# An attention kernel: the output gate moved from GpSimd to VectorE, the last two heads transposed by TensorE, loads and stores in halves and quarters

## The chip, the cores and the metric

The kernel runs on one core of a Trainium2 chip. The core has five engines with queues of their own: TensorE (PE in the profile, its weight loads PEld), VectorE (DVE), ScalarE (ACT), GpSimd (POOL) and SyncE (SP), which here only issues DMAs. The engines meet at semaphores. The metric is device time in microseconds (us) of one launch; smaller is better.

## The reference

Input x is 8 sequences (batches) of 512 tokens with 256 features. What is computed, cut to what matters:

```python
xn = layernorm(x)
q  = rmsnorm(xn @ q_a_w.T) @ q_b_w.T            # 16 heads, 128 + 64 (rotary) columns
c, k_rope = split(xn @ kv_a_w.T)                # latent of 64, rotary part of 64
kv = rmsnorm(c) @ kv_b_w.T                      # per head: keys 128, values 128
scores = (q_nope @ k_nope.T + rope(q_rope) @ rope(k_rope).T) * SCALING
attn = softmax(causal(scores)); s = (attn @ v) @ o_w.T
h = gelu(xe @ w1 + b1); g = silu(h @ w2 + b2)   # 8 experts, each 64 tokens of a batch
out = x + s * g
```

All is float32. The kernel keeps that accuracy by splitting factors into a high and a low part, so one product is three matmuls (high by high, high by low, low by high).

## The kernel before

A first stage (`front`, until about 226 us of the profiled span) normalises the tokens, folds weights and computes the experts' output, which goes to `z_scratch` in device memory. The second stage (`attend`) is what the change touches. It is a loop over steps that every engine runs in its own code: 64 steps a batch, 512 in all, and 19 more at the end. A step is one head and one tile t of 128 query rows; t = 0 to 3 sees 128, 256, 384 and 512 keys. Head h has the steps 4h to 4h + 3. What else is done at a step is set by constants (line 49 to 65) and by a list of timed jobs (`timed`, L742 to L753), which is sorted by step; jobs share three PSUM banks in turn.

The work of one tile, in order of time:

- TensorE makes the scores in one of two score banks (L1131 for t = 0, L1069 with `keyt`, `qt` for the others). It waits until VectorE has emptied that bank two steps before (`s_scores_free`, L1127).
- VectorE adds the mask, scales and finds the row maximum (L1027, `probs` and `neg_max`); that frees the bank. ScalarE takes the exponential with its row sums (L968), a step later.
- The probabilities of a head lie in ten blocks of 128 by 128. ScalarE scales them to float16, the high part (L977), and VectorE makes the low part as the remainder (L1055), each in two pieces of 768 and 512 columns. SyncE has both parts transposed by DMA (L857 high, L860 low) into `turned`.
- TensorE multiplies them with the latents, 13 steps after the head's first score (`MIX`, L1160, 30 matmuls). VectorE divides by the sums (`mixed`, L1044). Every second head, TensorE transposes `mixed` of a pair (job `mixedT`, L1111), ScalarE and VectorE make its parts `mt_h` (L956) and `mt_l` (L1000), and four steps later TensorE projects the pair into two output banks (L1069 with `wo_h`, `wo_l`, twelve matmuls).
- Beside this the queries of the heads to come are made (L1101), copied (L950), rotated by GpSimd (L795, L796, L801), transposed (L1107) and split (L953, L954, L998), and the latents of the next batch.

Once a batch comes the gate: SyncE loads a batch of z into `gate` (L869) at head 8 of its own order, ScalarE takes tanh(z/2) into `aside` at step 44 (L981), GpSimd adds one (L918) and multiplies with z (L920) at step 46 of its own order. At head 14 SyncE loads x into `aside` (L875). In steps 17 and 18 of the next batch VectorE multiplies the projected output with `gate` (L1062), GpSimd adds x (L926), and at head 5 SyncE stores the result (L864). At head 10 SyncE loads the tokens of the batch after the next (L847). Each of these DMAs moves 512 KB (the tokens twice as much in two).

Every engine works in the order of its code, so an instruction that waits holds up all behind it.

Of the kernel before, what the change touches and what calls it, by code (L numbers as in the profile page):

```python
# [29 lines left out]
P = 128  # L30
# [33 lines left out]
TANH_STEP, GATE_STEP, OUT_STEPS = 44, 46, (17, 18)  # L64
STORE_HEAD, GATE_HEAD, TOKENS_HEAD, RESIDUAL_HEAD = 5, 8, 10, 14
# [581 lines left out]
def attend(nc, own, bank, keep, xt_dram, z_dram, x, cos_t, sin_t, out):  # L647
# [56 lines left out]
    s_raised = sem("tanh_plus_one_ready")  # L704
# [38 lines left out]
    for b in range(BATCH):  # L743
# [9 lines left out]
        timed += [(UNITS * b + 2 * TILES * j + MIXED_TURN, ("mixedT", b, j)) for j in range(PAIRS)]  # L753
    timed.sort(key=lambda job: job[0])
# [10 lines left out]
    HEAD_COUNT = BATCH * HEADS  # L765
# [67 lines left out]
    with nc.Block() as block:  # L833

        @block.sync
        def _(sp):
# [6 lines left out]
            def load_tokens(b):  # L843

                sp.wait_ge(s_work, number["latent", b - 1, TILES - 1] + 1)
                for part in range(2):
                    sp.dma_start(fp(xs[:, part, :, :]), xt_dram[:, part, :, b * SEQ:(b + 1) * SEQ]).then_inc(s_xs, 16)  # L847

            load_tokens(1)
            sp.wait_ge(keep["s_zst"], 32 * EXPERTS)  # L850
            for b in range(BATCH):
                rows = slice(b * SEQ, (b + 1) * SEQ)
                for h in range(HEADS):
                    n = HEADS * b + h
                    sp.wait_ge(s_mix, n + 1)
                    sp.wait_ge(s_hi, 2 * (n + 1))
                    sp.dma_start_transpose(turned[:, h % 4, 0:SPAN, :], split[:, h % 2, 0, :]) \  # L857
                        .then_inc(s_hi_turned[h % 2], 16)
                    sp.wait_ge(s_lo, 4 + 2 * (n + 1))
                    sp.dma_start_transpose(turned[:, h % 4, SPAN:2 * SPAN, :], split[:, h % 2, 1, :]) \  # L860
                        .then_inc(s_lo_turned[h % 2], 16)
                    if h == STORE_HEAD and b > 0:
                        sp.wait_ge(s_result, 2 * b)
                        sp.dma_start(out[(b - 1) * SEQ:b * SEQ, :].rearrange("(t p) d -> p t d", p=P), gate[:, :, :]) \  # L864
                            .then_inc(s_stored, 16)
                    if h == GATE_HEAD:
                        if b > 0:
                            sp.wait_ge(s_stored, 16 * b)
                        sp.dma_start(gate[:, :, :], z_dram[rows, :].rearrange("(t p) d -> p t d", p=P)) \  # L869
                            .then_inc(s_gate, 16)  # L870
                    if h == TOKENS_HEAD and b + 2 < BATCH:
                        load_tokens(b + 2)
                    if h == RESIDUAL_HEAD:
                        sp.wait_ge(s_gated, b + 1)
                        sp.dma_start(aside[:, :, :], x[rows, :].rearrange("(t p) d -> p t d", p=P)) \  # L875
                            .then_inc(s_residual, 16)
            sp.wait_ge(s_result, 2 * BATCH)
            sp.dma_start(out[(BATCH - 1) * SEQ:BATCH * SEQ, :].rearrange("(t p) d -> p t d", p=P), gate[:, :, :]) \
                .then_inc(s_stored, 16)
            sp.wait_ge(s_xs, 32 * BATCH)  # L880
            sp.wait_ge(s_stored, 16 * BATCH)

        @block.gpsimd
        def _(pool):
# [22 lines left out]
            for s in range(STEPS):  # L907
# [288 lines left out]
```

## Time and profile before

| | us |
|---|---|
| median of 3 runs | 1014.58 (1013.52 to 1014.89) |
| the profiled execution's own time | 1014.1 |
| its span, first to last instruction | 1012.3 |

| engine | busy us | share of the span |
|---|---|---|
| TensorE | 951.5 | 94% |
| VectorE | 861.0 | 85% |
| ScalarE | 776.9 | 77% |
| GpSimd | 595.3 | 59% |

The span and the execution's own time differ by 1.8 us, which lie around the first and last instruction. Busy shares are means over two stages and an ending that have different limits, so the rows further down come from single stretches. A matmul's end is modelled in the trace: in a row of matmuls the starts tell the pace, and the last one seems to last about 0.1 to 0.2 us longer than it holds up the next.

### The profile page before, as it was taken

Reading aid. Unit: us, or ns where it says so; the run is one execution under the profiler, and the core shown is the slowest. Engines: PE = TensorE matmul, PEld = TensorE weight load, DVE = VectorE, ACT = ScalarE, POOL = GpSimd, SP = SyncE. Lnnn points to the kernel's source line nnn. Section 1 sums busy time; section 2 is a strip of 40 time slices with the busy share of each in tenths; the row PEclk is TensorE's granted clock in tenths of the full one; section 3 lists DMA queues with packets and bytes.
Section 4 is the critical chain, followed back from the end, with each engine's and each line's share of the span. In section 5 each row is a group of like instructions: output and inputs, shape, how many; then the busy total and the mean of one; then the engine's idle time right before and its main releaser. Section 6 shows DMA issues by size and latency. Waiting matters only on the chain.

```text
span 1012.3 us, 26198 instructions
## 1 busy us (share of the span) xinstructions
PE 951.5 (94%) x9079; PEld 852.9 (84%) x9079; DVE 861.0 (85%) x2298; ACT 776.9 (77%) x2207; POOL 595.3 (59%) x761
## 2 busy tenths in 40 slices
PE   5999999987899999999999999999999999999985
PEld 4888888875798899898889888998988898888874
DVE  6978787755789989989899989899898999899983
ACT  3444445433989899988989898999889898988981
POOL 3323243212787579749866976797488659766320
PEclk9999999997999999999999999999999999999997
DMA  9685747302467767976798677688857886877894
GB/s 311 198 240 171 230 155 212 122 25 70 70 112 145 165 119 129 178 139 107 149 167 141 124 143 167 120 134 174 146 105 138 172 145 127 138 116 141 148 159 99
DMA packets 405170, 148.12 MB, mean 146 GB/s; under 512 B 347312, under 2 KB 398896, under 8 KB 405040
## 3 DMA queue, kind: packets, MB, share of 16 engines
q1 hardware_dynamic: 404128, 146.06, 69.6%
q8 instruction: 73, 1.20, 0.5%
q14 instruction: 57, 0.47, 0.2%
q10 hardware_dynamic: 912, 0.39, 0.1%
HBM read 45.75 MB, written 16.78 MB: 62 GB/s over the span
## 4 chain that ended last, share of the span: by engine, by line
PE 65%; DVE 6%; issue 2%; ACT 1%; POOL 1%; DMA 1%; SPq 0%; DVEq 0%; POOLq 0%
PE bank L1069 31%; PE bank L1101 13%; PE bank L1160 11%; PE bank L1107 5%; DVE split L1055 3%; PE bank L1131 3%; PE bank L1111 2%; DVE probs L1027 1%; DMA turned<-split 1%; PE bank L1087 0%; ACT probs L968 0%; PE bank L1089 0%; PE bank L1090 0%; POOL q_tok L801 0%; POOL q_turn L795 0%
## 5 line engine op out<-in xcount | busy, mean ns | idle before, releaser
L968 ACT ACTIVATE probs<-probs,neg_max 128x128 f32<-128x128 f32 (+3 forms) x512 | 292.4, 571 | 26.1 <-DVE neg_max L1027 24.5
L1027 DVE CUSTOM_DVE_ANT_0 probs<-bank,mask 128x128 f32<-128x128 f32 (+3 forms) x512 | 248.6, 486 | 66.2 <-PE bank L1069 56.6
L1055 DVE SCALAR_TENSOR_TENSOR split<-probs,split 128x768 f16<-128x768 f32 (+1 forms) x256 | 262.4, 1025 | 0.6 <-ACT split L977 0.6
L795 POOL TENSOR_TENSOR q_turn<-q_tok,cos 128x256 f32<-128x256 f32 x124 | 112.7, 909 | 147.9 <-ACT q_tok L950 132.3
L977 ACT ACTIVATE split<-probs 128x768 f16<-128x768 f32 (+1 forms) x256 | 190.3, 744 | 0.0
L1069 PE MATMUL bank<-keyt_h,qt_h 128*128 128x256 f32 (+2 forms) x384 | 146.4, 381 | 21.5 <-DVE neg_max L1027 19.3
L1160 PE MATMUL bank<-lat,turned 128*128 128x64 f16 x3840 | 134.4, 193 | 5.5 <-issue 5.5
L801 POOL TENSOR_TENSOR q_tok<-q_turn 128x256 f32<-128x256 f32 x124 | 124.8, 1007 | 9.7
L1069 PE MATMUL bank<-keyt_h,qt_l 128*128 128x256 f32 (+2 forms) x384 | 129.5, 337 | 0.0
L1160 PEld LDWEIGHTS bank<-lat,turned 128*128 128x128 f16 x3840 | 119.4, 98 | 11.9 <-issue 4.2
L1069 PE MATMUL bank<-keyt_l,qt_h 128*128 128x256 f32 (+2 forms) x384 | 129.2, 336 | 0.0
L453 ACT ACTIVATE gelu<-bank,b1t 128x512 f32<-128x512 f32 x64 | 44.2, 690 | 107.6 <-PE bank L624 106.6
L365 POOL TENSOR_TENSOR w_l<-w_in,w_h 128x256 fp32r<-128x256 f32 x64 | 51.0, 801 | 104.2 <-ACT w_h L405 104.2
L1069 PEld LDWEIGHTS bank<-keyt_h,qt_h 128*128 128x128 f32 x384 | 72.2, 188 | 38.2 <-DVE neg_max L1027 32.1
L968 ACT ACTIVATION_READ_ACCUMULATOR probs<-probs,neg_max 128x1 f32 x512 | 103.5, 202 | 0.0
L1101 PE MATMUL bank<-wq_l,qlt_h 128*128 128x512 f32 x256 | 102.2, 399 | 0.0
L1101 PE MATMUL bank<-wq_h,qlt_h 128*128 128x512 f32 x256 | 102.1, 399 | 0.0
L950 ACT COPY q_tok<-bank 128x512 f32<-128x512 f32 x128 | 76.0, 593 | 32.8 <-PE bank L1101 31.9
L796 POOL TENSOR_TENSOR q_turn<-q_tok,sin 128x256 f32<-128x256 f32 x124 | 100.1, 808 | 0.0
L1069 PE MATMUL bank<-wo_h,mt_h 128*128 128x256 f32 x256 | 78.3, 306 | 1.4 <-DVE mt_l L1000 1.4
L1107 PEld LDWEIGHTS bank<-ident,q_tok 128*128 128x128 f32 x512 | 63.7, 141 | 17.7 <-ACT q_tok L950 1.3
L1069 PEld LDWEIGHTS bank<-keyt_l,qt_h 128*128 128x128 f32 x384 | 72.7, 189 | 5.7
(132 smaller groups left out, 2551.6 us busy)
## 6 DMA issues: line engine op xcount, KB each, us to landing
w_in<-in_L_ffn_w SPq DMA_DIRECT2D x16, 1024.0 KB, 7.5
xs<-xt_scratch SPq DMA_DIRECT2D x16, 512.0 KB, 5.0
x_in<-in_L_attn_hidden_states SPq DMA_DIRECT2D x8, 512.0 KB, 5.0
xt_scratch<-xt_h SPq DMA_DIRECT2D x8, 512.0 KB, 5.5
xt_scratch<-xt_l SPq DMA_DIRECT2D x8, 512.0 KB, 6.4
z_scratch<-z SPq DMA_DIRECT2D x16, 256.0 KB, 3.6
turned<-split SPq DMA_TRANSPOSE x256, 3.5
gate<-z_scratch SPq DMA_DIRECT2D x8, 512.0 KB, 4.6
```

The lines of the kernel that those rows point to most:

```text
L795: engine.tensor_tensor(q_turn[:, 0], tok, cos[:, t, :].unsqueeze(1).to_broadcast([P, GH, ROPE]), ALU.mult)
L796: engine.tensor_tensor(q_turn[:, 1].rearrange("p h (a f) -> p h a f", a=2), tok.rearrange("p h (a f) -> p h a f", a=2)[:, :, ::-1, :], sin ...
L801: engine.tensor_tensor(tok, q_turn[:, 0], q_turn[:, 1], ALU.add).then_inc(s_qtok, 1)
L950: ins = act.copy(q_tok[:, g % 2, t, :, :], ps[:, :].rearrange("p (h f) -> p h f", h=GH))
L968: act.activation(span, span, ACT.Exp, scale=-1.0, bias=neg_max[:, t:t + 1], accum_out=sums[:, h % 2, t:t + 1]).then_inc(s_probs, 1)
L977: act.activation(split[:, h % 2, 0, cols], probs[:, h % 2, cols], ACT.Copy, scale=P_SCALE) \
L1027: dve.tensor_tensor_reduce(out=probs[:, h % 2, home(t)], in0=score_bank[s % 2][:, 0:N], in1=mask[:, SEQ - N:SEQ], scale=-SCALE, scalar=-NE ...
L1055: dve.scalar_tensor_tensor(split[:, h % 2, 1, cols], probs[:, h % 2, cols], P_SCALE, split[:, h % 2, 0, cols], ALU.mult, ALU.subtract).the ...
L1069: ins = pe.matmul(ps, a, w, start=(first and i == 0), stop=(last and i == 2))
L1101: ins = pe.matmul(ps[:, :], a, w, start=(i == 0), stop=(i == len(pairs) - 1))
L1107: ins = pe.transpose(ps[:, t * P:(t + 1) * P], q_tok[:, g % 2, t, j, :], ident[:, :])
L1160: ins = pe.matmul(mix_bank[:, t * KV_LORA:(t + 1) * KV_LORA], turned[:, h % 4, part * SPAN + START[t] + k, :], lat[:, row, of, :], start=( ...
```

## The change

Four edits, all in `attend`:

1. The gate. GpSimd's two instructions over 1024 columns go; VectorE makes (tanh + 1) * z in one instruction for each half of 512 columns, at steps 46 and 50.
2. The last two heads (126 and 127 of 128). Their probabilities are not split and transposed by DMA. A new job `probsT` has TensorE transpose them out of `probs` in three groups of 3, 3 and 4 blocks; ScalarE writes the high part from PSUM into `turned`, VectorE the low part.
3. The projection. Its twelve matmuls come in another order: first the eight that need `mt_h` alone, then the four that need `mt_l`.
4. SyncE's DMAs. Store, gate and x come in halves, the tokens in quarters, at heads of their own; the last batch's result is stored in two halves.

```diff
-TANH_STEP, GATE_STEP, OUT_STEPS = 44, 46, (17, 18)
-STORE_HEAD, GATE_HEAD, TOKENS_HEAD, RESIDUAL_HEAD = 5, 8, 10, 14
+TANH_STEP, GATE_STEPS, OUT_STEPS = 44, (46, 50), (17, 18)
+BY_TENSOR, BLOCKS = 2, ((0, 3), (3, 6), (6, 10))
+BLOCK_STEPS = ((4, 5, 6), (4, 4, 5))
+STORE_HEADS, GATE_HEADS, TOKENS_HEADS, RESIDUAL_HEADS = (5, 6), (7, 8), (10, 11, 12, 13), (14, 15)
...
+    for i, steps in enumerate(BLOCK_STEPS):
+        timed += [(TILES * (BY_DMA + i) + s, ("probsT", BY_DMA + i, part)) for part, s in enumerate(steps)]
... SyncE
+                    if n < BY_DMA:
...
                     if h in RESIDUAL_HEADS:
+                        half = RESIDUAL_HEADS.index(h)
+                        sp.wait_ge(s_gated, 2 * (b + 1))
+                        sp.dma_start(aside[:, 2 * half:2 * half + 2, :], half_rows(x, b, half)) \
...
+            for half in range(2):
+                sp.wait_ge(s_result, 2 * BATCH - 1 + half)
+                sp.dma_start(half_rows(out, BATCH - 1, half), gate[:, 2 * half:2 * half + 2, :]).then_inc(s_stored, 16)
... GpSimd
-                if s % UNITS == GATE_STEP:
-                    pool.wait_ge(s_tanh, b + 1)
-                    pool.tensor_scalar(aside[:, :, :], aside[:, :, :], 1.0, None, ALU.add).then_inc(s_raised, 1)
-                    pool.wait_ge(s_raised, b + 1)
-                    pool.tensor_tensor(gate[:, :, :], aside[:, :, :], gate[:, :, :], ALU.mult).then_inc(s_gated, 1)
... ScalarE, take(n)
+                elif kind == "probsT":
+                    h, (lo, hi) = b, BLOCKS[at]
+                    act.wait_ge(s_mix, h + 1)
+                    ins = act.activation(turned[:, h % 4, lo:hi, :],
+                                         ps[:, 0:(hi - lo) * P].rearrange("p (a c) -> p a c", c=P), ACT.Copy,
+                                         scale=P_SCALE)
... VectorE
+                elif kind == "probsT":
+                    h, (lo, hi) = b, BLOCKS[at]
+                    ins = dve.scalar_tensor_tensor(turned[:, h % 4, SPAN + lo:SPAN + hi, :],
+                                                   ps[:, 0:(hi - lo) * P].rearrange("p (a c) -> p a c", c=P),
+                                                   P_SCALE, turned[:, h % 4, lo:hi, :], ALU.mult, ALU.subtract)
...
+                if s % UNITS in GATE_STEPS:
+                    half = GATE_STEPS.index(s % UNITS)
+                    dve.wait_ge(s_tanh, s // UNITS + 1)
+                    rows = slice(2 * half, 2 * half + 2)
+                    dve.scalar_tensor_tensor(gate[:, rows, :], aside[:, rows, :], 1.0, gate[:, rows, :], ALU.add,
+                                             ALU.mult).then_inc(s_gated, 1)
... TensorE
+                elif kind == "probsT":
+                    h, (lo, hi) = b, BLOCKS[at]
+                    pe.wait_ge(s_probs, 4 + TILES * h + at + 2)
+                    for i in range(lo, hi):
+                        ins = pe.transpose(ps[:, (i - lo) * P:(i - lo + 1) * P], probs[:, h % 2, i * P:(i + 1) * P],
+                                           ident[:, :])
...
-                    pe.wait_ge(*left(number["mixedT", b, j]))
+                    pe.wait_ge(s_work_hi, number["mixedT", b, j] + 1)
...
+                    for low in range(2):
+                        if low:
+                            pe.wait_ge(*left(number["mixedT", b, j]))
+                        for t in range(TILES):
+                            a = (mt_l if low else mt_h)[:, j % 2, t * P:(t + 1) * P]
+                            for w in (keep["wo_h"], keep["wo_l"])[:2 - low]:
...
+                    if h < BY_DMA:
+                        pe.wait_ge(s_hi_turned[h % 2], 16 + 16 * (h // 2 + 1))
+                        pe.wait_ge(s_lo_turned[h % 2], 16 + 16 * (h // 2 + 1))
+                    else:
+                        pe.wait_ge(*left(number["probsT", h, len(BLOCKS) - 1]))
```

VectorE around step 50 of a batch, before (L1027 is the mask and maximum of a tile, listed as ISA; `split` is the low part):

```order
L1027 ISA probs,neg_max<-bank,mask 128x384
L1027 ISA neg_max 128x1
L1044 TENSOR_TENSOR mixed<-bank,inv_sums 128x4x64
L1055 SCALAR_TENSOR_TENSOR split<-probs,split 128x768
L1027 ISA probs,neg_max<-bank,mask 128x512
L1027 ISA neg_max 128x1
L1054 RECIPROCAL inv_sums<-sums 128x4
L1055 SCALAR_TENSOR_TENSOR split<-probs,split 128x512
L1027 ISA probs,neg_max<-bank,mask 128x128
```

and after the change (the line numbers are those of the changed file: L1046 for L1027, L1077 for L1055):

```order
L1046 ISA probs,neg_max<-bank,mask 128x384
L1046 ISA neg_max 128x1
L1063 TENSOR_TENSOR mixed<-bank,inv_sums 128x4x64
L1077 SCALAR_TENSOR_TENSOR split<-probs,split 128x768
L1083 SCALAR_TENSOR_TENSOR gate<-aside,gate 128x512
L1046 ISA probs,neg_max<-bank,mask 128x512
L1046 ISA neg_max 128x1
L1076 RECIPROCAL inv_sums<-sums 128x4
L1077 SCALAR_TENSOR_TENSOR split<-probs,split 128x512
L1046 ISA probs,neg_max<-bank,mask 128x128
```

The new instruction (`gate<-aside,gate`) stands behind the low part of 768 columns and ahead of the maximum over 512 keys; the other half stands at the same place four steps earlier.

TensorE behind the last scores, before (the last matmul of the projection of the sixth pair, then the mixing of head 125, the transposes of the seventh pair, the mixing of head 126, and the first matmul of the seventh pair's projection):

```order
L1069 MATMUL bank<-wo_h,mt_l 128x256
L1160 MATMUL bank<-lat,turned 128x64 x30
L1111 MATMUL bank<-ident,mixed 128x128 x4
L1160 MATMUL bank<-lat,turned 128x64 x30
L1069 MATMUL bank<-wo_h,mt_h 128x256
```

and after (L1140 is the new job, L1201 the mixing, L1145 `mixedT`, L1184 the projection):

```order
L1184 MATMUL bank<-wo_h,mt_l 128x256 x4
L1140 MATMUL bank<-ident,probs 128x128 x6
L1201 MATMUL bank<-lat,turned 128x64 x30
L1140 MATMUL bank<-ident,probs 128x128 x4
L1145 MATMUL bank<-ident,mixed 128x128 x4
L1201 MATMUL bank<-lat,turned 128x64 x30
L1184 MATMUL bank<-wo_h,mt_h 128x256
```

Ten transposes of head 127 stand around the mixing of head 125; those of head 126 stand further up, between the scores of head 127.

VectorE over the same stretch, before:

```order
L1027 ISA probs,neg_max<-bank,mask 128x512
L1027 ISA neg_max 128x1
L1054 RECIPROCAL inv_sums<-sums 128x4
L1055 SCALAR_TENSOR_TENSOR split<-probs,split 128x512
L1044 TENSOR_TENSOR mixed<-bank,inv_sums 128x4x64
L1055 SCALAR_TENSOR_TENSOR split<-probs,split 128x768
L1054 RECIPROCAL inv_sums<-sums 128x4
L1055 SCALAR_TENSOR_TENSOR split<-probs,split 128x512
L1000 TENSOR_TENSOR mt_l<-bank,mt_h 128x512
L1044 TENSOR_TENSOR mixed<-bank,inv_sums 128x4x64 x2
```

and after (L1015 is the low part from PSUM, L1063 `mixed`, L1019 `mt_l`):

```order
L1046 ISA probs,neg_max<-bank,mask 128x512
L1046 ISA neg_max 128x1
L1015 SCALAR_TENSOR_TENSOR turned<-bank,turned 128x512
L1071 RECIPROCAL inv_sums<-sums 128x4
L1015 SCALAR_TENSOR_TENSOR turned<-bank,turned 128x384 x2
L1015 SCALAR_TENSOR_TENSOR turned<-bank,turned 128x512
L1063 TENSOR_TENSOR mixed<-bank,inv_sums 128x4x64
L1071 RECIPROCAL inv_sums<-sums 128x4
L1019 TENSOR_TENSOR mt_l<-bank,mt_h 128x512
L1063 TENSOR_TENSOR mixed<-bank,inv_sums 128x4x64 x2
```

`mixed` of head 125, which stood ahead of the two low parts of head 127, now stands behind its three low parts.

## Rows read from the trace of the kernel before

**Rows 1.** Windows: length; PE, PEld, DVE, ACT, POOL busy; clock, DMA share, GB/s.

```profile
400.00:500.00 100.00, 97.80 (x1053) 88.98 (x1053) 91.46 (x260) 90.61 (x266) 75.23 (x100) 1.00 0.75 141
```

**Rows 2.** Timeline, TensorE, second batch: start, length, instruction, idle time before it and releaser.

```profile
422.20 0.36 PE L1069 MATMUL bank<-keyt_h,qt_h 128*128 128x256 f32 x1
...
425.13 0.44 PE L1069 MATMUL bank<-keyt_h,qt_h 128*128 128x384 f32 x1 [1.44 <-DVE neg_max L1027]
```

**Rows 3.** Timeline, VectorE, same place.

```profile
419.53 0.56 DVE L1027 CUSTOM_DVE_ANT_0 probs<-bank,mask 128x384 f32<-128x384 f32 x1 [0.84 <-PE bank L1069]
...
420.35 0.95 DVE L1055 SCALAR_TENSOR_TENSOR split<-probs,split 128x768 f16<-128x768 f32 x1
421.38 0.69 DVE L1027 CUSTOM_DVE_ANT_0 probs<-bank,mask 128x512 f32<-128x512 f32 x1
...
422.09 2.65 DVE L1055 SCALAR_TENSOR_TENSOR split<-probs,split 128x512 f16<-128x512 f32 x1
```

**Rows 4.** Timeline, GpSimd, same place, and ScalarE's copy that starts its next work.

```profile
421.81 2.38 POOL L920 TENSOR_TENSOR gate<-aside,gate 128x1024 f32<-128x1024 f32 x1
...
420.69 0.59 ACT L950 COPY q_tok<-bank 128x512 f32<-128x512 f32 x1 [0.53 <-PE bank L1101]
```

**Rows 5.** One line's instructions (L527, L1055): ns shortest/median/longest, first and last start, shape.

```profile
L527 DVE TENSOR_TENSOR act_l<-gelu,act_h x64: 691/1130/1170, 18.8 to 221.6; 128x512 fp32r<-128x512 f32 x64
...
L1055 DVE SCALAR_TENSOR_TENSOR split<-probs,split x256: 651/949/2730, 263.9 to 992.0; 128x768 f16<-128x768 f32 x128
```

**Rows 6.** Timeline, VectorE, the gate of the last batch.

```profile
972.14 2.28 DVE L1055 SCALAR_TENSOR_TENSOR split<-probs,split 128x768 f16<-128x768 f32 x1
```

**Rows 7.** Timeline, TensorE, the end.

```profile
987.54 0.28 PE L1069 MATMUL bank<-wo_h,mt_h 128*128 128x256 f32 x1
...
988.83 0.28 PE L1069 MATMUL bank<-wo_h,mt_l 128*128 128x256 f32 x1
...
990.60 0.63 PE L1111 MATMUL bank<-ident,mixed 128*128 128x128 f32 x4 [0.61 <-DVE mixed L1044]
993.61 1.31 PE L1160 MATMUL bank<-lat,turned 128*128 128x64 f16 x30 [2.37 <-issue]
...
999.67 1.03 PE L1160 MATMUL bank<-lat,turned 128*128 128x64 f16 x30 [2.04 <-issue]
1001.31 1.09 PE L1111 MATMUL bank<-ident,mixed 128*128 128x128 f32 x4 [0.61 <-DVE mixed L1044]
1003.80 0.58 PE L1069 MATMUL bank<-wo_h,mt_h 128*128 128x256 f32 x1 [1.40 <-DVE mt_l L1000]
...
1006.31 0.41 PE L1069 MATMUL bank<-wo_h,mt_l 128*128 128x256 f32 x1
```

**Rows 8.** Timeline, the other engines and SyncE's issues, the end.

```profile
989.46 0.72 ACT L968 ACTIVATE probs<-probs,neg_max 128x512 f32<-128x512 f32 x1 [1.10 <-DVE neg_max L1027]
...
1002.44 0.59 ACT L956 CAST mt_h<-bank 128x512 fp32r<-128x512 f32 x1 [10.44 <-PE bank L1111]
...
1000.74 0.42 DVE L1044 TENSOR_TENSOR mixed<-bank,inv_sums 128x256 f32<-128x256 f32 x1 [5.36 <-PE bank L1160]
1003.06 0.69 DVE L1000 TENSOR_TENSOR mt_l<-bank,mt_h 128x512 fp32r<-128x512 f32 x1 [1.89 <-ACT mt_h L956]
...
1006.32 2.54 POOL L926 TENSOR_TENSOR gate<-gate,aside 128x512 f32<-128x512 f32 x2 [32.72 <-DVE gate L1062]
...
991.51 0.69 SPq L875 DMA_DIRECT2D aside<-in_L_attn_hidden_states  x1
...
993.68 2.80 SPq L860 DMA_TRANSPOSE turned<-split  x1
1008.89 0.38 SPq L878 DMA_DIRECT2D out<-gate  x1
```

**Rows 9.** Windows of 1 us, columns as in Rows 1.

```profile
994.00:995.00 1.00, 1.00 (x23) 1.00 (x20) 0.05 (x1) 0.00 (x0) 0.00 (x0) 0.59 0.79 268
...
974.00:975.00 1.00, 0.00 (x0) 0.00 (x0) 1.00 (x4) 0.00 (x0) 0.00 (x0) 1.00 1.12 215
```

More of the change, by code:

```diff
@@ L841, in _, with load_tokens @@
                 sp.dma_start(table[:, :, :], values_of.rearrange("(t p) f -> p t f", p=P)).then_inc(s_rope, 16)
-            def load_tokens(b):
+            def load_tokens(b, piece):
                 sp.wait_ge(s_work, number["latent", b - 1, TILES - 1] + 1)
-                for part in range(2):
-                    sp.dma_start(fp(xs[:, part, :, :]), xt_dram[:, part, :, b * SEQ:(b + 1) * SEQ]).then_inc(s_xs, 16)
-            load_tokens(1)
+                part, k = divmod(piece, KD)
+                sp.dma_start(fp(xs[:, part, k, :]), xt_dram[:, part, k, b * SEQ:(b + 1) * SEQ]).then_inc(s_xs, 16)
@@ L850, in _, with half_rows @@
+            def half_rows(of, b, half):
+                first = b * SEQ + half * SEQ // 2
+                return of[first:first + SEQ // 2, :].rearrange("(t p) d -> p t d", p=P)
+            for piece in range(2 * KD):
+                load_tokens(1, piece)
             sp.wait_ge(keep["s_zst"], 32 * EXPERTS)
             for b in range(BATCH):
-                rows = slice(b * SEQ, (b + 1) * SEQ)
                 for h in range(HEADS):
                     n = HEADS * b + h
[L855 to L864, printed above, removed]
+                    if n < BY_DMA:
+                        sp.wait_ge(s_mix, n + 1)
+                        sp.wait_ge(s_hi, 2 * (n + 1))
+                        sp.dma_start_transpose(turned[:, h % 4, 0:SPAN, :], split[:, h % 2, 0, :]) \
+                            .then_inc(s_hi_turned[h % 2], 16)
+                        sp.wait_ge(s_lo, 4 + 2 * (n + 1))
+                        sp.dma_start_transpose(turned[:, h % 4, SPAN:2 * SPAN, :], split[:, h % 2, 1, :]) \
+                            .then_inc(s_lo_turned[h % 2], 16)
+                    if h in STORE_HEADS and b > 0:
+                        half = STORE_HEADS.index(h)
+                        sp.wait_ge(s_result, 2 * (b - 1) + half + 1)
+                        sp.dma_start(half_rows(out, b - 1, half), gate[:, 2 * half:2 * half + 2, :]) \
@@ L865, in _ @@
                             .then_inc(s_stored, 16)
-                    if h == GATE_HEAD:
+                    if h in GATE_HEADS:
+                        half = GATE_HEADS.index(h)
                         if b > 0:
[L868 to L872, printed above, removed]
@@ L873, in _ @@
-                    if h == RESIDUAL_HEAD:
-                        sp.wait_ge(s_gated, b + 1)
-                        sp.dma_start(aside[:, :, :], x[rows, :].rearrange("(t p) d -> p t d", p=P)) \
-                            .then_inc(s_residual, 16)
[L877 to L881, printed above, removed]
+                            sp.wait_ge(s_stored, 32 * b)
@@ new lines, in _ @@
+                        sp.dma_start(gate[:, 2 * half:2 * half + 2, :], half_rows(z_dram, b, half)).then_inc(s_gate, 16)
+                    if h in TOKENS_HEADS and b + 2 < BATCH:
+                        load_tokens(b + 2, TOKENS_HEADS.index(h))
+                    if h in RESIDUAL_HEADS:
+                        half = RESIDUAL_HEADS.index(h)
+                        sp.wait_ge(s_gated, 2 * (b + 1))
+                        sp.dma_start(aside[:, 2 * half:2 * half + 2, :], half_rows(x, b, half)) \
+                            .then_inc(s_residual, 16)
@@ L973, in _ @@
                     h = head_at(s, LAG_H[part])
-                    if h is not None:
+                    if h is not None and h < BY_DMA:
                         act.wait_ge(s_probs, 4 + TILES * h + TILES - 1 + part)
@@ L1049, in _ @@
                     h = head_at(s, LAG_L[part])
-                    if h is not None:
+                    if h is not None and h >= BY_DMA and part == 1:
+                        dve.wait_ge(s_probs, 4 + TILES * h + TILES)
+                        dve.reciprocal(inv_sums[:, h % 4, :], sums[:, h % 2, :]).then_inc(s_inv, 1)
+                    if h is not None and h < BY_DMA:
                         dve.wait_ge(s_hi, 2 * h + part + 1)
@@ L1139, in _ @@
                     b, j = n
[L1140 removed]
+                    pe.wait_ge(s_work_hi, number["mixedT", b, j] + 1)
                     if j == 0:
                         pe.wait_ge(s_out, 2 * b + 2)
[L1143 to L1150 removed]
+                    for low in range(2):
[4 more added lines that the diff above has]
+                            for w in (keep["wo_h"], keep["wo_l"])[:2 - low]:
+                                ins = pe.matmul(out_bank[t // 2][:, t % 2 * DIM:(t % 2 + 1) * DIM], a, w[:, j, :],
+                                                start=(j == 0 and t % 2 == 0 and w is keep["wo_h"] and not low),
+                                                stop=(j == PAIRS - 1 and t % 2 == 1 and low == 1))
+                            if j == PAIRS - 1 and t % 2 == 1 and low:
+                                ins.then_inc(s_projected, 1)
                 h = head_at(s, MIX)
                 if h is not None:
[L1153 to L1154 removed]
+                    if h < BY_DMA:
[3 more added lines that the diff above has]
+                        pe.wait_ge(*left(number["probsT", h, len(BLOCKS) - 1]))
                     pe.wait_ge(s_mix_free, h + 1)
```

23 lines of the change are left out of this document (8 added, 15 removed).

## The prediction

> **What bounds the kernel now.** I read the windows first. In the middle of the second stage TensorE is busy 97.8 of 100 us at full clock, VectorE 91.5, ScalarE 90.6 [rows 1]. So TensorE sets the pace there, and what is taken off another engine shortens nothing unless it ends a wait of TensorE's. Next I went through TensorE's timeline for idle time. A batch has one long gap, always at the same place: 1.44 us before the scores of a tile with 384 keys [rows 2]. It occurs in the first seven batches, with 1.39 to 1.44 us. VectorE's row of the same moment tells why: the low part of 512 columns, which takes 0.65 at its shortest [rows 5], takes 2.65 and ends at 424.74 [rows 3]. GpSimd's multiplication for the gate ends at 421.81 + 2.38 = 424.19 [rows 4], so the low part starts in earnest only then. Behind it in VectorE's order stands the row maximum that frees the score bank, and for that TensorE waits. The gate on GpSimd thus costs TensorE 1.4 us a batch through a block on VectorE.
>
> Third, the end. The last scores' exponential starts at 989.46 [rows 8]. From then on TensorE works in pieces: it waits 2.37 us for the transposes of head 126 and 2.04 for those of head 127, whose DMA was issued at 993.68, behind the load of x at 991.51 [rows 7, 8]. The mixing of head 127 starts only at 999.67, and the store is issued at 1008.89. Over this stretch the granted clock falls to half: a window in which TensorE is busy throughout shows 0.59, on its way to 0.5 [rows 9], and four transposes take 1.09 us that took 0.63 at 990.60 [rows 7].
>
> **The change, part by part.** *The gate.* Two GpSimd instructions a batch go, and with them the 1.44 us gap. Added on VectorE are two instructions of 512 columns with both inputs in SBUF as float32. The trace has none of this form there; the nearest is L527, also 512 columns from two such inputs, 0.69 us at its shortest and 1.17 at its longest [rows 5]. I take 0.69, of which I estimate that 0.6 holds up what follows, since VectorE's rows overlap a little at their ends.
>
> The first half (step 46) stands in a head without projection, and the next head has one. VectorE sits idle for 0.84 us at step 50 [rows 3], which takes up 0.6: I cost it at nothing. Without that cover it is 0.6. The second half (step 50) stands behind the low part that ends at 420.35 + 0.95 = 421.30. The maximum over 512 keys, which started at 421.38 and ended at 422.07, then starts at about 421.82, so 0.44 later; TensorE wanted its result at 422.20 [rows 2, 3] and had some 0.06 to spare, so it now waits 0.38. After that GpSimd may be in the way again: its next rotation follows ScalarE's copy, which ends at 420.69 + 0.59 = 421.28 [rows 4], so that it runs about when the low part of 512 wants to start. L527's rows put the price of such a meeting at 1.17 - 0.69 = 0.48; TensorE's new wait hides part of it. So the gain a batch lies between 1.44 - 0.38 = 1.06 without and 1.06 - 0.38 = 0.7 with the meeting. I take 0.9, and 7 x 0.9 = 6.3 us. The ends are 7 x 0.3 = 2 (both meetings uncovered) and 7 x 1.44 = 10.
>
> In the last batch no queries are made for a next one, GpSimd has nothing to rotate, and VectorE itself is the slow one. There GpSimd's block cost VectorE 2.28 - 0.95 = 1.33 us [rows 6, 3], and two halves of 0.6 bring back 1.2: gain 0.1 to 0.2, I take 0.2; ends -0.6 and 1.3.
>
> *The last two heads.* The ten transposes of head 126 stand between the scores of head 127, where TensorE waited for VectorE; at 0.11 each (four in 0.63 with the end, [rows 7]) they are 1.1 us and I hide them there, so that the last exponential still ends at 990.2. If not, 1 us. From there, on the clock of before and at full clock: TensorE is by then through the sixth pair's projection (987.54 to 988.95, 1.4 us [rows 7]) and goes on with six transposes of head 127, the mixing of head 125 (0.9) and the last four transposes, to about 991.9. ScalarE's high part 0.59 (taken from the copy of 512 columns [rows 8]) and VectorE's low part 0.69 (from `mt_l`, the same way) bring 993.1. Only then comes `mixed` of head 125, which stands behind that low part now: 0.42 to 993.5; before, this was done by 990.6, so here the change is 3 us late. Then transposes 0.63 and the mixing of head 126, 1.03, to 995.1, with no DMA to wait for; `mt_h` and `mt_l` run beside the mixing. Projection 1.4 to 996.4, and the mixing of head 127 starts there instead of at 999.67: 3.3 us earlier. From its start to GpSimd's last addition it took 1006.32 + 2.54 - 999.67 = 9.2 us; at full clock 1.03 + 0.42 + 0.63 + 0.59 + 1.4 + 0.69 + 2.54 and 0.25 for the handovers make 7.55, so 1.65 less. Together 4.9. The load of x now goes out when head 125's transposes are issued, with nothing behind it.
>
> *The order of the projection.* In the middle TensorE does not wait for `mt_l`, so nothing. At the end eight matmuls can run while `mt_l` is made, about 0.7 us; but the first output half is now ready two matmuls before the second instead of six, and GpSimd's two additions follow from the first half. I count it at zero; ends -0.3 and 0.7.
>
> *SyncE's halves and quarters.* Seven more DMAs a batch, some 0.6 to 0.7 us each on SyncE's queue [rows 8], 4 to 5 us spread over 93. They delay transposes by less than 1 us, and TensorE waits for no transpose in the middle (they have thirteen steps), so nothing; if that cover went, 1 us a batch. The last store has half of its bytes left at the end. From issue to the end of the span it took 1012.3 - 1008.9 = 3.4; between 0 and half of it, 1.7, I take 0.7.
>
> The sum: 6.3 + 0.2 + 4.9 + 0.7 = 12.1. Against the profiled execution's 1014.1 that gives 1002.0; the median of the runs, 1014.58, stands 0.5 above it, so **1002.5**.
>
> **The rivals.** *The clock falls at the end.* It fell after TensorE's idle 2.37 us, but it held 1.00 through a microsecond of 974 to 975 in which TensorE did nothing at all [rows 9]. In the new order the longest idle piece is 991.9 to 993.6, with work close behind it. If it falls there, two transposes cost 0.46 more each, two mixings 0.28 and two projections 1.1 (1006.31 - 1003.80 for the starts of twelve, against 1.29 [rows 7]): 3.5 together, 1006. The Trainium skill says that a throttled clock is the default and activity releases it (TensorE: Matmul & The Clock Gate, Part 1: The HAM clock gate); this trace agrees with its 0.59 at 994, and by that rule alone the end would come out at 1006.
>
> *The second half of the gate meets GpSimd each time.* Then 2 us instead of 6.3: 1006.8. For it speaks that GpSimd's rotation is due at 421.3, against it that the first of the two to ask seems to go first.
>
> *The gap only moves.* If VectorE's 91% leaves no room and TensorE waits 1.4 us somewhere else in each batch, the middle gives nothing: 1008.8. Against it the 0.84 idle at step 50.
>
> *The gate is dearer on VectorE than on GpSimd (slower).* Both halves find GpSimd at work (0.6 + 0.48 each), and the low part behind each is blocked once more (0.48), with no idle time to take any of it up: 3.1 us a batch against 1.44, so 7 x 1.7 = 12 lost and 5.6 gained at the end: 1021. It decides from 1.44 + 5.8 / 7 = 2.3 us a batch. The Trainium skill has the rule (SBUF — State Buffer, Who interferes with whom): a VectorE instruction with two SBUF inputs and a GpSimd instruction that reads SBUF exclude each other for their whole length. The trace agrees: 2.65 us for 0.65. Against the rival stands that GpSimd's pieces of rotation are short and that it has 25% idle time [rows 1].
>
> **How the numbers follow.** Forecast 0.53, the clock 0.25, the meeting 0.12, the moved gap 0.05, slower 0.03, and 0.02 for a mix of these near no change. The likeliest case's own range is 1000 to 1004.5. The ends of the terms reach from 1014.6 - 10 - 0.2 - 4.9 - 1.7 = 998 to 1008.8. The range of 998.5 to 1007.5 leaves out the moved gap and the slower case. A measurement of this kernel can tell 0.2%, 2 us, from no change: faster 0.95, same 0.02, slower 0.03.
>
> **What would show it.** In the changed kernel's TensorE timeline the 1.4 us gap should be gone in seven batches and one of about 0.4 should stand one score earlier; the low part of 512 at that place should take 0.65 to 1.2. The two gate pieces should be at 0.69, up to 1.2. At the end no wait for transposes by DMA, the mixing of head 127 about 3 us earlier against the last exponential, transposes of `mixed` at 0.63, and a store of 256 KB. A gate piece of over 1.5 us, a wait of 1 us or more elsewhere in each batch, or TensorE at half clock behind 994 would make the prediction wrong.

## The result, and the profile after

| | before | after |
|---|---|---|
| median on the same chip, us | 1014.74 (1013.52 to 1015.15, 4 runs) | 1001.82 (1000.39 to 1002.41, 4 runs) |
| the profiled execution's own time, us | 1014.1 | 1002.4 |
| its span, us | 1012.3 | 1000.6 |

The ratio is 0.9873, 95% interval 0.9856 to 0.9890. The forecast was 1002.5, 998.5 to 1007.5.

To see where the time came from I cut both spans at instructions that every kernel here has: the first exponential of the second stage, ScalarE's tanh of each batch (eight), the last exponential, and the end of GpSimd's last addition.

| stretch, us | before | after | gain | forecast |
|---|---|---|---|---|
| start of the span to the first exponential | 258.18 | 259.12 | -0.94 | 0 |
| first exponential to first tanh | 61.85 | 61.72 | 0.13 | 0 |
| first to eighth tanh, seven batches | 646.50 | 640.03 | 6.47 | 6.3 |
| eighth tanh to the last exponential | 22.93 | 22.17 | 0.76 | 0.2 |
| last exponential to the end of GpSimd's last addition | 19.40 | 14.91 | 4.49 | 4.9 |
| from there to the end of the span | 3.44 | 2.67 | 0.77 | 0.7 |
| sum | 1012.30 | 1000.62 | 11.68 | 12.1 |

The first row is not the change's: in the twelve profiles of this study the first exponential starts anywhere between 257.3 and 259.3, and a second profile of the changed kernel has it at 258.36. The spans are therefore better compared from there on: 754.1 before, 741.5 after.

**The middle.** First the window that [rows 1] shows for before: TensorE's busy time goes from 97.80 to 99.09 in 100 us.

```profile
400.00:500.00 100.00, 99.09 (x1067) 90.05 (x1066) 91.77 (x263) 91.41 (x268) 71.29 (x98) 1.00 0.79 144
```

TensorE's timeline of the place of [rows 2]: start, length, instruction. The scores with 384 keys now follow with no idle time named. The first row is of the kernel before, the others are of the changed one.

```profile
421.84 0.60 PE L1111 MATMUL bank<-ident,mixed 128*128 128x128 f32 x4
...
421.83 0.60 PE L1145 MATMUL bank<-ident,mixed 128*128 128x128 f32 x4
422.55 0.39 PE L1097 MATMUL bank<-keyt_h,qt_h 128*128 128x256 f32 x1
...
424.11 0.44 PE L1097 MATMUL bank<-keyt_h,qt_h 128*128 128x384 f32 x1
```

VectorE and GpSimd at the same place, which answer to [rows 3] and [rows 4]:

```profile
421.20 0.69 DVE L1083 SCALAR_TENSOR_TENSOR gate<-aside,gate 128x512 f32<-128x512 f32 x1
421.80 0.69 DVE L1046 CUSTOM_DVE_ANT_0 probs<-bank,mask 128x512 f32<-128x512 f32 x1
...
422.50 1.22 DVE L1077 SCALAR_TENSOR_TENSOR split<-probs,split 128x512 f16<-128x512 f32 x1
421.36 1.12 POOL L801 TENSOR_TENSOR q_turn<-q_tok,cos 128x256 f32<-128x256 f32 x1 [2.48 <-ACT q_tok L958]
422.44 0.73 POOL L802 TENSOR_TENSOR q_turn<-q_tok,sin 128x256 f32<-128x256 f32 x1
```

The low part of 512 columns takes 1.22 instead of 2.65. The gate's half comes first (421.20) and GpSimd's rotation, which asks at 421.36, pays: 1.12 where its like takes 0.73. The maximum over 512 starts at 421.80 and ends at 422.49, and TensorE goes on at 422.55. From the start of its transposes to these scores it takes 0.72 instead of 0.36 (421.84 to 422.20, [rows 2]): this is the new wait, 0.36. The low part behind it meets GpSimd's next piece, which asked 0.06 earlier. That is not new: of the low parts of 512 columns 50 of 128 took 1.1 to 1.3 before the change, 63 of 126 do now, and TensorE does not wait for them. All sixteen halves of the gate keep their length (ns shortest, median, longest):

```profile
L1083 DVE SCALAR_TENSOR_TENSOR gate<-aside,gate x16: 683/685/687, 323.4 to 968.1; 128x512 f32<-128x512 f32 x16
```

**The end.** TensorE from its last transposes of `probs` on, for [rows 7]:

```profile
983.37 0.82 PE L1140 MATMUL bank<-ident,probs 128*128 128x128 f32 x6
...
984.90 0.64 PE L1140 MATMUL bank<-ident,probs 128*128 128x128 f32 x4
987.37 0.63 PE L1145 MATMUL bank<-ident,mixed 128*128 128x128 f32 x4 [1.84 <-DVE mixed L1063]
987.84 1.04 PE L1201 MATMUL bank<-lat,turned 128*128 128x64 f16 x30
...
990.20 1.05 PE L1201 MATMUL bank<-lat,turned 128*128 128x64 f16 x30
991.86 0.63 PE L1145 MATMUL bank<-ident,mixed 128*128 128x128 f32 x4 [0.61 <-DVE mixed L1063]
993.16 0.38 PE L1184 MATMUL bank<-wo_h,mt_h 128*128 128x256 f32 x1 [0.68 <-ACT mt_h L970]
```

The other engines and SyncE's issues, for [rows 8]:

```profile
983.04 0.72 ACT L982 ACTIVATE probs<-probs,neg_max 128x512 f32<-128x512 f32 x1 [0.38 <-DVE neg_max L1046]
...
986.20 0.69 DVE L1015 SCALAR_TENSOR_TENSOR turned<-bank,turned 128x512 f16<-128x512 f32 x1 [0.76 <-ACT turned L966]
986.81 0.41 DVE L1063 TENSOR_TENSOR mixed<-bank,inv_sums 128x256 f32<-128x256 f32 x1
995.47 2.48 POOL L934 TENSOR_TENSOR gate<-gate,aside 128x512 f32<-128x512 f32 x2 [49.66 <-DVE gate L1090]
996.76 1.60 SPq L892 DMA_DIRECT2D out<-gate  x2
```

No wait for a DMA is left (the waits of 2.37 and 2.04 of [rows 7]). The mixing of head 127 starts 990.20 - 983.04 = 7.16 us behind the last exponential instead of 999.67 - 989.46 = 10.21. Four transposes take 0.63, and the granted clock stays at 1.00, the level of 2.4 GHz, to the end of TensorE's work, where [rows 9] show 0.59:

```profile
990.00:998.00 8.00, 3.54 (x50) 2.97 (x48) 2.40 (x4) 0.59 (x1) 2.48 (x2) 1.00 0.04 14
```

### The profile page after: what moved, and what is told of

Same layout as the page of the kernel before. It is cut to its first block, busy times and chain, and to the rows that moved or that the text cites. A ratio compares the mean times of both kernels' runs of the same rounds, so it can differ in the third digit from the quotient of the medians.

```text
span 1000.6 us, 26278 instructions
## 1 busy us (share of the span) xinstructions
PE 955.4 (95%) x9099; PEld 855.5 (86%) x9099; DVE 858.9 (86%) x2316; ACT 777.1 (78%) x2209; POOL 555.5 (56%) x745
## 4 chain that ended last, share of the span: by engine, by line
PE 64%; DVE 7%; issue 3%; ACT 2%; POOL 1%; POOLq 0%; DVEq 0%
PE bank L1097 22%; PE bank L1129 14%; PE bank L1201 10%; PE bank L1184 8%; PE bank L1135 5%; PE bank L1165 2%; DVE probs L1046 2%; DVE split L1077 2%; PE bank L1145 2%; ACT probs L982 1%; DVE mt_l L1019 0%; PE bank L1115 0%; DVE neg_max L1046 0%; DVE mixed L1063 0%; ACT q_tok L958 0%
## 5 line engine op out<-in xcount | busy, mean ns | idle before, releaser
L1046 DVE CUSTOM_DVE_ANT_0 probs<-bank,mask 128x128 f32<-128x128 f32 (+3 forms) x512 | 248.4, 486 | 60.1 <-PE bank L1097 50.5
L1077 DVE SCALAR_TENSOR_TENSOR split<-probs,split 128x768 f16<-128x768 f32 x252 | 249.0, 988 | 0.0
L991 ACT ACTIVATE split<-probs 128x768 f16<-128x768 f32 x252 | 187.6, 744 | 0.0
L807 POOL TENSOR_TENSOR q_tok<-q_turn 128x256 f32<-128x256 f32 x124 | 129.7, 1046 | 9.7
L1201 PE MATMUL bank<-lat,turned 128*128 128x64 f16 x3840 | 134.2, 193 | 0.7 <-issue 0.6
L1201 PEld LDWEIGHTS bank<-lat,turned 128*128 128x128 f16 x3840 | 119.3, 98 | 6.6 <-issue 1.0
L802 POOL TENSOR_TENSOR q_turn<-q_tok,sin 128x256 f32<-128x256 f32 x124 | 96.9, 781 | 0.0
L1135 PE MATMUL bank<-ident,q_tok 128*128 128x128 f32 x512 | 76.3, 272 | 0.8 <-POOL q_tok L807 0.8
```

Of the source, the lines that this page charges most:

```text
L802: engine.tensor_tensor(q_turn[:, 1].rearrange("p h (a f) -> p h a f", a=2), tok.rearrange("p h (a f) -> p h a f", a=2)[:, :, ::-1, :], sin ...
L807: engine.tensor_tensor(tok, q_turn[:, 0], q_turn[:, 1], ALU.add).then_inc(s_qtok, 1)
L991: act.activation(split[:, h % 2, 0, cols], probs[:, h % 2, cols], ACT.Copy, scale=P_SCALE) \
L1046: dve.tensor_tensor_reduce(out=probs[:, h % 2, home(t)], in0=score_bank[s % 2][:, 0:N], in1=mask[:, SEQ - N:SEQ], scale=-SCALE, scalar=-NE ...
L1077: dve.scalar_tensor_tensor(split[:, h % 2, 1, cols], probs[:, h % 2, cols], P_SCALE, split[:, h % 2, 0, cols], ALU.mult, ALU.subtract).the ...
L1135: ins = pe.transpose(ps[:, t * P:(t + 1) * P], q_tok[:, g % 2, t, j, :], ident[:, :])
```

## The experiments

My theory: each term of the sum stands by itself, and the projection's order and the halves of the DMAs are worth nothing in time. Its rivals: the gap went for another reason than GpSimd's two-input instruction; a part that I costed at nothing is needed for another part's gain. Medians are given with the ratio to the kernel before on the same chip and its interval.

**The gate alone, and the other edits' heads alone.** The first is the kernel before with the gate as in the change. The second has the last two heads on TensorE, with the gate on GpSimd, whole DMAs and the old order of the projection.

```diff
e1_gate_only (against before)
-TANH_STEP, GATE_STEP, OUT_STEPS = 44, 46, (17, 18)
+TANH_STEP, GATE_STEPS, OUT_STEPS = 44, (46, 50), (17, 18)
... the gate's two GpSimd instructions go, VectorE's one for each half comes
e2_heads_only (against before)
+BY_TENSOR, BLOCKS = 2, ((0, 3), (3, 6), (6, 10))
+BLOCK_STEPS = ((4, 5, 6), (4, 4, 5))
... the job probsT on TensorE, ScalarE and VectorE
```

> The kernel before with the gate alone moved to VectorE (two halves at steps 46 and 50). My theory: the gate on GpSimd blocked VectorE's low part, and that made TensorE wait 1.4 us a batch; the move gains 0.9 us in each of seven batches and a little in the last, so 6.5 us: about 1008.2. Rival, the spread DMAs and the end carry the gain: within 2 us of the kernel before. Rival, the gap only moves: TensorE waits 1.4 us somewhere else in each batch and the time stays.

> The kernel before with the last two heads transposed by TensorE alone (gate on GpSimd, DMAs whole, old order of the projection). My theory: the end is 4.9 us shorter, 3.3 of it from the earlier mixing of head 127 and 1.6 from the clock, and nothing else changes: about 1009.8. Rival, the clock falls as before, since the gap ahead of the mixing of head 126 is still 1.7 us: only 1.4 us, 1013.3.

Measured: the gate alone 1009.96 (ratio 0.9959, 0.9947 to 0.9972), 4.3 us faster than before; the heads alone 1011.15 (0.9971, 0.9960 to 0.9982), 3.1. Together 7.4, where the prediction has 6.3 + 0.2 + 4.9 = 11.4 for these two parts: the terms don't stand by themselves. In the gate alone the 1.44 gap is gone, but three batches take 93.0 to 93.25 and one 92.7 instead of the 92.3 that the first six have in the changed kernel, and the end is 0.68 longer than before (20.08). One of these places on TensorE, with the DMA issues ahead of it, and the mixing of head 127:

```profile
522.32 0.86 PE L1160 MATMUL bank<-lat,turned 128*128 128x64 f16 x24 [0.79 <-issue]
512.05 1.71 SPq L846 DMA_DIRECT2D xs<-xt_scratch  x2
513.86 2.00 SPq L856 DMA_TRANSPOSE turned<-split  x1
516.08 2.85 SPq L859 DMA_TRANSPOSE turned<-split  x1
995.88 1.76 PE L1160 MATMUL bank<-lat,turned 128*128 128x64 f16 x30 [2.59 <-issue]
```

TensorE's mixing waits 0.79 for transposes that were issued behind the tokens' load of a megabyte, in 2.0 and 2.85 us where an undisturbed issue takes 1.3. The longer end is the clock's: the mixing of head 127 starts 10.17 behind the last exponential, as before (10.21), but takes 1.76 where it took 1.03 [rows 7]. The granted clock is 0.50 from 991.4 to 1003.6 here; before, it was at 1.00 once more from 997.6 to 1001.0, when that mixing ran. In the heads alone the middle stands as before (93.2 to 93.3, with the gap, and with whole loads no wait for transposes of 0.3 or more), and the end shortens from 19.40 to 16.40. The gap, and the last projection:

```profile
425.44 0.44 PE L1091 MATMUL bank<-keyt_h,qt_h 128*128 128x384 f32 x1 [1.44 <-DVE neg_max L1046]
...
1001.08 0.39 PE L1091 MATMUL bank<-wo_h,mt_h 128*128 128x256 f32 x1 [1.40 <-DVE mt_l L1019]
...
1001.46 0.41 PE L1091 MATMUL bank<-wo_h,mt_l 128*128 128x256 f32 x1
```

The granted clock falls inside this projection: it is 1.00 from 1000.6 to 1001.3 and 0.50 from 1001.5 on, before the six matmuls of the first output half are through.

**The order of the projection put back.**

```diff
e3_old_projection (against the changed kernel)
-                    pe.wait_ge(s_work_hi, number["mixedT", b, j] + 1)
+                    pe.wait_ge(*left(number["mixedT", b, j]))
... the twelve matmuls in their old order
```

> The changed kernel with the projection's twelve matmuls in the old order. My theory: no difference in the middle and 0 (-0.3 to 0.7) at the end, so about 1001.8. Rival, TensorE's start on the high part ahead of the low part saves its 0.7 us at the end: 1002.5; or the extra wait in the middle of each projection costs TensorE something 64 times: then this kernel is faster.

Measured: 1003.49 (0.9895, 0.9881 to 0.9908), 1.7 above the changed kernel. The two intervals overlap, so the time alone does not settle it. In the profile the middle is the same (92.30 a batch) and the end 15.95 instead of 14.91, 1.04 longer. TensorE:

```profile
988.61 0.38 PE L1097 MATMUL bank<-wo_h,mt_h 128*128 128x256 f32 x1 [0.53 <-DVE mt_l L1019]
...
993.81 0.38 PE L1097 MATMUL bank<-wo_h,mt_h 128*128 128x256 f32 x1 [1.40 <-DVE mt_l L1019]
...
994.79 0.42 PE L1097 MATMUL bank<-wo_l,mt_h 128*128 128x256 f32 x1
995.00 0.42 PE L1097 MATMUL bank<-wo_h,mt_l 128*128 128x256 f32 x1
```

Both last projections wait for `mt_l`, 0.53 and 1.40, where the changed kernel waits nothing and 0.68. The first of them stands ahead of the mixing of head 127, which starts 7.88 behind the last exponential instead of 7.16: 0.72 of the 1.04. The other 0.32 come behind it, in the last projection. From 994.79 on the matmuls are 0.21 apart where the changed kernel's are 0.12: the granted clock is 0.50 here. That costs nothing, since the first output half, on which GpSimd's additions follow, is through by then (VectorE takes it up at 994.82). The heads alone stand as here up to the last projection, 11.55 and 11.56 behind the last exponential; there the clock fell 0.3 us into it and not 0.85, and the end is 0.45 longer.

**SyncE's DMAs whole again.**

```diff
e4_whole_dmas (against the changed kernel)
-STORE_HEADS, GATE_HEADS, TOKENS_HEADS, RESIDUAL_HEADS = (5, 6), (7, 8), (10, 11, 12, 13), (14, 15)
+STORE_HEAD, GATE_HEAD, TOKENS_HEAD, RESIDUAL_HEAD = 5, 8, 10, 14
... and the last store in one piece
```

> The changed kernel with store, gate, tokens and x in whole DMAs at the old heads, the last store whole too. My theory: 0.7 us slower by the last store alone, about 1002.5, with TensorE's middle as it is (no wait for transposes there). Rival, the spreading is what keeps transposes on time: 3 us or more slower, with waits of TensorE for transposes in the middle.

Measured: 1004.29 (0.9902, 0.9888 to 0.9915), 2.5 above the changed kernel, with intervals that just overlap. In its profile the last store takes 3.44 instead of 2.67 (0.77), the end before it is equal to the hundredth (14.91), and the seven batches take 641.76 instead of 640.03 (1.73). TensorE and SyncE's queue in the first batch:

```profile
335.53 1.03 PE L1195 MATMUL bank<-lat,turned 128*128 128x64 f16 x30 [0.47 <-issue]
325.59 1.20 SPq L853 DMA_DIRECT2D xs<-xt_scratch  x2
326.88 2.25 SPq L864 DMA_TRANSPOSE turned<-split  x1
329.62 2.35 SPq L867 DMA_TRANSPOSE turned<-split  x1
332.06 2.47 SPq L864 DMA_TRANSPOSE turned<-split  x1
```

and the changed kernel's queue at that place, with the first two quarters of the tokens:

```profile
327.38 0.68 SPq L853 DMA_DIRECT2D xs<-xt_scratch  x1
328.15 1.38 SPq L868 DMA_TRANSPOSE turned<-split  x1
331.43 2.11 SPq L871 DMA_TRANSPOSE turned<-split  x1
333.59 0.58 SPq L853 DMA_DIRECT2D xs<-xt_scratch  x1
334.27 1.34 SPq L868 DMA_TRANSPOSE turned<-split  x1
```

Behind this whole load three transposes in a row are slow to issue and TensorE waits; between quarters one is, and it does not. Behind the other five loads of e4 two or three of the next four issues take 2 us or more, and of its seven batches four are longer than the changed kernel's. The run puts all of SyncE's DMAs back together, so it does not single out the tokens.

**One input instead of two.** The gate stays on GpSimd, but its multiplication becomes one by a constant, of the same length; the tanh is left out of the result.

```diff
e5_one_input (against before)
-pool.tensor_tensor(gate[:, :, :], aside[:, :, :], gate[:, :, :], ALU.mult)
+pool.tensor_scalar(gate[:, :, :], gate[:, :, :], 1.0, None, ALU.mult)
```

> The kernel before, but GpSimd's multiplication for the gate has one input (it multiplies z by 1.0; the tanh is left out of the result). GpSimd works as long as before (2.8 us against 2.4). My theory: VectorE's low part is blocked because both it and GpSimd's instruction have two inputs in SBUF; with one input the 1.44 us gap is gone in seven batches, 10 us less, of which late transposes behind the whole tokens load give back 2 to 3: about 1007. Rival, any long work of GpSimd holds VectorE up: the gap stays, 1014.

Measured: 1006.66 (0.9926, 0.9911 to 0.9940). The gap is gone. VectorE's low parts beside GpSimd's two instructions, and below the dots the meeting in the last batch:

```profile
418.89 0.95 DVE L1055 SCALAR_TENSOR_TENSOR split<-probs,split 128x768 f16<-128x768 f32 x1
...
420.63 1.30 DVE L1055 SCALAR_TENSOR_TENSOR split<-probs,split 128x512 f16<-128x512 f32 x1
417.46 2.80 POOL L918 TENSOR_SCALAR aside<-aside 128x1024 f32<-128x1024 f32 x1
420.35 2.78 POOL L920 TENSOR_SCALAR gate<-gate 128x1024 f32<-128x1024 f32 x1
...
960.08 1.81 DVE L1055 SCALAR_TENSOR_TENSOR split<-probs,split 128x768 f16<-128x768 f32 x1
960.05 2.79 POOL L918 TENSOR_SCALAR aside<-aside 128x1024 f32<-128x1024 f32 x1 [16.04 <-ACT aside L981]
```

GpSimd is as long at it as before (2.78, [rows 4] 2.38), yet the low part that starts within it takes 1.30 and not to its end. One input does hold VectorE up, but only for a while: with 0.65 to do, this low part gets on at about 421.28, 0.93 behind GpSimd's start; the one in the last batch, with 0.95 to do, at 960.94, 0.89 behind it; and the one of 768 columns at 418.89, 1.43 behind GpSimd's start, takes its usual 0.95, as before [rows 3], when it stood beside the same instruction (418.92 to 421.72). With two inputs the low part got on only 2.28 behind GpSimd's start, at 424.09 [rows 3, 4]. So the gap came from GpSimd's instruction with two inputs; whether from the second input or from the operation, which changed with it, this run does not tell. The Trainium skill (SBUF — State Buffer, Who interferes with whom) has a two-input VectorE instruction contend with a GpSimd instruction that reads SBUF. The trace agrees, but with one input the hold was 0.9 of GpSimd's 2.8 us, not its whole length, which the prediction took for the rule. Undisturbed batches take 91.87 here, 0.43 less than in the changed kernel: which I take as the price of VectorE's two halves. Three batches take 92.1 to 92.9; in two of them TensorE's mixing waits for late transposes again, 0.85 and 0.77 (at 520.33 and 613.12).

**The load of x one head earlier,** to see what of the end is that load ahead of the last transposes.

```diff
e6_x_earlier (against before)
-STORE_HEAD, GATE_HEAD, TOKENS_HEAD, RESIDUAL_HEAD = 5, 8, 10, 14
+STORE_HEAD, GATE_HEAD, TOKENS_HEAD, RESIDUAL_HEAD = 5, 8, 10, 13
```

> The kernel before with the load of x one head earlier (13 for 14), so that it is not ahead of head 127's transposes. Theory of the DMA: most of what the heads on TensorE gain is that their data is not behind this load; the mixing of head 127 then starts 2 to 3 us earlier and the time is 1011 to 1012, like the kernel with the heads alone (1011.15). Rival: the transposes by DMA are late in themselves, and the time stays within 1 us of 1014.3.

Measured: 1013.54 (1011.1 to 1014.48 in ten runs; 0.9989, 0.9980 to 0.9999). The end shortens to 17.69, by 1.7. Head 127's transposes are then waited for 0.81 only, but head 126's as long as ever:

```profile
994.82 1.13 PE L1160 MATMUL bank<-lat,turned 128*128 128x64 f16 x30 [2.51 <-issue]
```

So the load was behind the second wait, not the first. By its ratio the time gains 1.1 (0.1 to 2.0) of the 1.7, by the medians 0.6; in the profile some batches of the middle take up to 0.3 more. The ten runs part by the clock: the four shortest, 1011.1 to 1012.9, are the four with the highest mean granted clock, 0.989 to 0.990 against 0.983 to 0.985, and the profile is of one of the other six. The rest is left open.

**Two other places.** One moves the second half of the gate a head later, away from the rotation; the other lets `mixed` of head 125 go ahead of the last low part.

```diff
e7_gate_54 (against the changed kernel)
-TANH_STEP, GATE_STEPS, OUT_STEPS = 44, (46, 50), (17, 18)
+TANH_STEP, GATE_STEPS, OUT_STEPS = 44, (46, 54), (17, 18)
e8_late_block (against the changed kernel)
-BLOCK_STEPS = ((4, 5, 6), (4, 4, 5))
+BLOCK_STEPS = ((4, 5, 6), (4, 4, 6))
```

> The changed kernel with the gate's second half four steps later (54 for 50), behind a head without projection, like the first half. My theory: TensorE's 0.4 us wait behind the second half goes as it did for the first, 7 x 0.38 = 2.7 us less: 999.1. Rival: the 0.4 us is the price of any such instruction on VectorE and only moves to the next head: 1001.8.

> The changed kernel with the last group of head 127's transposes a step later, which puts VectorE's division for head 125 ahead of the last low part. My theory: the 1.8 us gap of TensorE ahead of the seventh pair's transposes shrinks to about 0.4, and all behind it comes 1.4 us earlier: 1000.4. Rival: the last low part, which the mixing of head 127 needs, sets the end anyway, and nothing changes: 1001.8.

The later half: 1001.60 (0.9880, 0.9863 to 0.9896), no different; its batches take 92.27. VectorE and GpSimd:

```profile
424.76 1.23 DVE L1083 SCALAR_TENSOR_TENSOR gate<-aside,gate 128x512 f32<-128x512 f32 x1
424.49 0.95 POOL L801 TENSOR_TENSOR q_turn<-q_tok,cos 128x256 f32<-128x256 f32 x1 [2.48 <-ACT q_tok L958]
```

Here GpSimd was first, and the half takes 1.23 instead of 0.69: the wait moved a head along, and a batch takes only 0.03 less.

The later block: 1000.16 (0.9862, 0.9847 to 0.9877). TensorE and VectorE at its end:

```profile
984.90 0.63 PE L1145 MATMUL bank<-ident,mixed 128*128 128x128 f32 x4 [0.39 <-DVE mixed L1063]
...
987.73 1.05 PE L1201 MATMUL bank<-lat,turned 128*128 128x64 f16 x30
984.34 0.41 DVE L1063 TENSOR_TENSOR mixed<-bank,inv_sums 128x256 f32<-128x256 f32 x1
985.18 0.69 DVE L1015 SCALAR_TENSOR_TENSOR turned<-bank,turned 128x512 f16<-128x512 f32 x1 [0.43 <-ACT turned L966]
```

`mixed` runs in time in which VectorE waited for ScalarE, TensorE waits 0.39 instead of 1.84, and the end is 13.47 instead of 14.91.

Its gain of 1.44 at the end is not far above the run-to-run spread, so both were run once more, side by side.

> The changed kernel once more, unaltered, on the same chip as the next run: 1001.0 to 1002.5 us by its first four times (1000.4 to 1002.4). Both theories give the same here; it is the measure for the next.

> The changed kernel with mixed's third and fourth pieces ahead of the last head's low part, again, timed beside the changed kernel on one chip. If the 1.44 us by which its end was shorter in the profile is real: 1.2 to 1.7 us below the changed kernel's median, 999.7 to 1000.7. If the first difference came from the start of the second stage, which varies by about a microsecond from run to run: within 0.5 us of it.

Measured: the changed kernel 1002.04 (1000.76 to 1003.84; 0.9886, 0.9869 to 0.9902), the later block 1000.18 (999.73 to 1000.86; 0.9865, 0.9850 to 0.9879). The ends in the two profiles are 14.92 and 13.45, as the first time. It is the fastest version here.

## Why the prediction was right, and which steps of it were not

The time came out within 0.7 us of the forecast. The two large terms came by the mechanism named, but each held a gain of a part that had been costed at nothing, so that the sum is this close is in part luck.

- **The gate, 6.3 forecast, 6.47 measured.** The gap of 1.44 is gone in all seven batches; a wait of 0.36 (0.38 forecast) stands one score earlier, behind the gate's second half. That GpSimd's multiplication caused the gap is shown by e5, where one input fewer removes it with GpSimd as busy as before. The meeting came too, only the other way round: the gate's halves never lengthen (0.685), GpSimd pays, and the low part behind takes 1.22.
- **SyncE's halves in the middle, "so nothing": this step failed.** I looked for waits on transposes in a trace in which the gap of 1.44 gave them time once a batch. With the gap, whole loads cause no such wait (before, e2; e6, with x moved, has one of 0.40); without it, they make TensorE wait 0.44 to 0.85 for transposes in some batches (e1, e4, e5); without it and with halves there is none. The halves are worth 1.73 us over seven batches in e4. My 6.3 thus leaned on a part that I costed at nothing. By the gate alone the seven batches gain 3.27; why e1 loses 1.5 more to late transposes than e4 is open. The count was off too: the halves add five DMAs a batch, not seven.
- **The order of the projection, "I count it at zero": this step failed.** It is worth 1.04 of the end in e3. I weighed the last projection alone; there the later first half takes back 0.4 of the delay of 0.72, and 0.32 stay. The one before it stands on the path to the mixing of head 127 and has no such loss: 0.72. My chain of the end had that projection at 1.4 with no wait for `mt_l`, so the term of 4.9 held the gain without saying so.
- **The last two heads, 4.9 forecast, 4.49 measured.** Link by link the chain came out: the mixing of head 127 starts 3.05 earlier against the last exponential (3.3 forecast), and from there to GpSimd's end it takes 7.75 (7.55 forecast, 9.2 before). Head 125's late `mixed` cost 1.44 and was seen beforehand; e8 takes it back. By e2 3.0 of the 4.5 come with the heads alone and the order adds 1.04 by e3; the 0.45 between e2's end and e3's is the clock's earlier fall in e2. So the heads by themselves, without that fall, gave 3.45 of the 4.9 that I charged to them.
- **The last batch, 0.2 forecast, 0.76 measured.** The heads alone give 0.29 there and the gate alone 0.64. GpSimd's block had cost 1.33 there, so by the gate alone VectorE's halves cost some 0.7, where I charged 1.2. Which idle time takes up the rest is open.
- **The last store, 0.7 forecast, 0.77 measured**, and 0.77 by e4.

The rival of the falling clock, at 0.25, did not come: TensorE stood idle for 1.84 and the clock held, while in e2 and e3, with waits of 1.84, 0.53, 0.61 and 1.40 in a row, it fell within the last projection, and in e2 that cost 0.45. (Its price adds up to 3.9 from its own rows, not 3.5, since two projections at the lower clock cost 1.2 more each.) The rival of the second half meeting GpSimd came in that they meet in all seven batches (GpSimd's piece takes 1.12 or 1.13 there), but VectorE was first and paid nothing; and by the prediction's own bounds such a meeting leaves 0.7 a batch, 4.9 us, not the 2 that it was priced at. The rival of the moved gap held for a third: 0.43 of the 1.44 stays by e5's undisturbed batches, 0.36 of it as the wait one score earlier; the forecast had 0.54. The slower one falls with the gate's sixteen equal durations.

## What to carry to other kernels

A wait that you remove can have hidden others: before costing a queue's delays at nothing, ask whether the cover is the very gap that goes. Where an end is a chain, weigh an edit at every link in which its instructions occur, not at the last one only. And of two instructions that exclude each other, place the one on the path to be the first to ask; moving it a head along only finds the next neighbour.

## What the runs showed of the hardware that was not expected

A GpSimd instruction of 2.8 us with one input held VectorE's two-input instructions only until about 0.9 us behind its own start (1.30 for 0.65, 1.81 for 0.95 in e5), where one of 2.38 with two inputs held them until 2.28 (2.65 for 0.65). In the batch of e4 shown above the three DMA transposes that follow a plain load of a megabyte on SyncE's queue took 2.25, 2.35 and 2.47 to issue instead of about 1.35; between loads of 256 KB one did, 2.11. And the second stage's first exponential starts up to 2.0 us earlier or later from profile to profile, by 1.4 in two profiles of one kernel (e8 and e10).
